# Mamba stage: three buffers for the convolved channels, and the output add placed behind the y steps on VectorE

### What does this kernel compute?

```python
def _expert(x, in_w, conv_w, conv_b, dt_bias, A_log, D_skip, norm_w, out_w):
    zxbcdt = x @ in_w
    z = zxbcdt[..., :D_INNER]                                  # 256
    xBC = zxbcdt[..., D_INNER:D_INNER + CONV_DIM]              # 512 channels
    dt = softplus(zxbcdt[..., -NHEADS:] + dt_bias)
    xBC = silu(sum(xp[:, k:k + T, :] * conv_w[:, k] for k in range(4)) + conv_b)
    xs, Bm, Cm = xBC[..., :256], xBC[..., 256:384], xBC[..., 384:]
    y = _ssd(xs * dt[..., None], dt * -exp(A_log), Bm, Cm)     # state-space scan
    y = (y + D_skip * xs) * silu(z)
    y = y * rsqrt(mean(y * y, -1) + 1e-05) * norm_w
    return y @ out_w
# out = sum over the 4 experts of softmax(x @ router_w)[e] * expert_e(x)
```

### What does the change do?

A third buffer for `xbc` lies in the memory of `xn`, which is idle in this loop; pass `pas` uses buffer `pas % 3`. Pieces start 13 steps ahead of unit 0 in place of 11, so that each piece is finished two steps earlier against the units. GpSimd's write of a piece waits for the mixing of the pass three back. On VectorE, the add of a unit moves from the start of step `t` (unit `t-7`) to behind `summed(t)` (unit `t-6`), which is ahead of the second tap.

```diff
-    PIECE = 11
+    PIECE = 13
...
+    third = k.xn[:, :, :].rearrange("p (b j) d -> p b (j d)", b=NB)
+
+    def channels(pas, blk):
+
+        return third[:, blk, :] if pas % 3 == 2 else xbc[:, pas % 3, blk, :]
...
-    steps = range(-PIECE, NU + CLOSE + 2)
+    steps = range(-PIECE, NU + CLOSE + 1)
...
-                inc(nc.tensor.matmul(bankCB, xbc[:, pas % 2, 2, cols], xbc[:, pas % 2, 3, cols], start=True, stop=True),
+                inc(nc.tensor.matmul(bankCB, channels(pas, 2)[:, cols], channels(pas, 3)[:, cols], start=True, stop=True),
                     b["cb"])
...
             for t in steps:
-                if ok(t - CLOSE - 1):
-                    add(t - CLOSE - 1)
                 if piece_of(t, 2) is not None:
                     tap(piece_of(t, 2), 2)
...
                 if ok(t):
                     summed(t)
+                if ok(t - CLOSE):
+                    add(t - CLOSE)
                 if piece_of(t, 1) is not None:
                     tap(piece_of(t, 1), 1)
...
                 wait(pool, a["sigmoid"], n + 1)
-                if pas >= 2:
-                    wait(pool, b["y"], (pas - 1) * NJ)
-                inc(G.tensor_tensor(xbc[:, pas % 2, blk, :], th[:, :], cv[:, n % 2, :], ALU.mult), a["silu"])
+                wait(pool, b["y"], (pas - 2) * NJ)
+                inc(G.tensor_tensor(channels(pas, blk), th[:, :], cv[:, n % 2, :], ALU.mult), a["silu"])
```

More of the change, by code:

```diff
@@ L1287, in open_unit @@
                 wait(pe, b["M"], u)
-                inc(nc.tensor.matmul(bankCB, xbc[:, pas % 2, 2, cols], xbc[:, pas % 2, 3, cols], start=True, stop=True),
+                inc(nc.tensor.matmul(bankCB, channels(pas, 2)[:, cols], channels(pas, 3)[:, cols], start=True, stop=True),
                     b["cb"])
                 for blk in range(3):
-                    ins = nc.tensor.transpose(bankX[:, blk * P:(blk + 1) * P], xbc[:, pas % 2, blk, cols], k.ident[:, :])
+                    ins = nc.tensor.transpose(bankX[:, blk * P:(blk + 1) * P], channels(pas, blk)[:, cols], k.ident[:, :])
                 inc(ins, b["x_turned"])
@@ L1310, in mix_unit @@
                 wait(pe, b["t2"], u)
-                nc.tensor.matmul(bankY[:, ZW:2 * ZW], xbc[:, pas % 2, 3, cols], state[:, e, :], start=True, stop=True)
+                nc.tensor.matmul(bankY[:, ZW:2 * ZW], channels(pas, 3)[:, cols], state[:, e, :], start=True, stop=True)
                 for h in range(MH):
@@ L1315, in mix_unit @@
                         blk = h // 2
-                        nc.tensor.matmul(bankY[:, blk * P:(blk + 1) * P], xbc[:, pas % 2, blk, cols],
+                        nc.tensor.matmul(bankY[:, blk * P:(blk + 1) * P], channels(pas, blk)[:, cols],
                                          m.diagD[:, e * 2 + blk, :], start=True, stop=False, skip_group_check=True)
```

### Where does the old version spend its time?

One profiled execution on the slowest core, in us unless ns is written; L12 is line 12 of the kernel. 1 busy time (PEld: TensorE's weight loads), 2 busy tenths in 40 slices (PEclk: granted clock), 3 DMA queues, 4 the chain that ended last, 5 costly groups with the idle time before them and its releaser, 6 DMA issues. The chain is left out here.

```text
span 2330.4 us, 38906 instructions
## 1 busy us (share of the span) xinstructions
PE 1774.1 (76%) x11182; PEld 1436.5 (62%) x11183; DVE 1356.5 (58%) x3442; ACT 826.6 (35%) x1791; POOL 996.3 (43%) x1144
## 2 busy tenths in 40 slices
PE   3989743888888888888896789833988389827883
PEld 3559731577777776777785459833876146626773
DVE  4445374767676767667754545467454634585455
ACT  1323212445445454444441223211554133204551
POOL 2017441455555555555552007611777100105773
PEclk9999855899999999999995899955999567658997
DMA  6001120000000000000004001150111200311114
GB/s 194 1 11 47 49 57 0 1 1 1 1 1 1 1 1 1 1 1 1 1 1 158 0 4 47 39 154 12 51 49 49 72 1 0 82 36 38 50 50 132
DMA packets 60844, 81.39 MB, mean 35 GB/s; under 512 B 24720, under 2 KB 30896, under 8 KB 60720
## 3 DMA queue, kind: packets, MB, share of 16 engines
q1 hardware_dynamic: 46640, 51.01, 7.0%
q0 software_dynamic: 14080, 28.86, 4.4%
HBM read 54.93 MB, written 24.90 MB: 34 GB/s over the span
## 5 line engine op out<-in xcount | busy, mean ns | idle before, releaser
L650 POOL DMA_INDIRECT rows_in<-xn_rows,slot_token x220 | 234.8, 1067 | 462.4 <-SPq L643 396.6
L656 POOL DMA_INDIRECT y_rows<-y,slot_row x220 | 217.1, 987 | 97.7 <-DVE y L781 45.5
L1426 DVE SCALAR_TENSOR_TENSOR cv<-ps,cw,cv 128x1021 f32<-128x1021 f32 (+2 forms) x192 | 244.8, 1275 | 12.2 <-ACT cv L1364 11.8
L684 PE MATMUL ps<-gT,w_slot 128*128 128x128 f32 x1760 | 248.7, 286 | 0.8 <-ACT gT L718 0.6
L1525 POOL TENSOR_TENSOR y<-t,sz 128x256 f32<-128x256 f32 x128 | 115.5, 903 | 307.5 <-DVE t L1462 307.5
L696 PE MATMUL ps<-w,inner_slot 128*128 x1760 | 237.8, 278 | 7.0 <-DVE y L787 4.8
L684 PEld LDWEIGHTS ps<-gT,w_slot 128*128 128x128 f32 x1760 | 219.8, 196 | 16.4 <-issue 5.4
L696 PEld LDWEIGHTS ps<-w,inner_slot 128*128 128x128 f32 x1760 | 213.7, 192 | 14.8 <-issue 12.5
L764 DVE TENSOR_TENSOR hb<-ps,b 128x512 f32<-128x512 f32 x142 | 98.2, 692 | 161.6 <-PE ps L684 160.9
L1503 POOL TENSOR_TENSOR xbc<-th,cv 128x1024 f32<-128x1024 f32 x64 | 150.9, 2358 | 67.7 <-DVE th L1431 67.7
L1269 PE MATMUL ps<-xnT,win 128*128 128x512 f32 x256 | 131.4, 638 | 25.5 <-DVE cv L1426 20.9
(11 more groups left out here) (246 smaller groups left out, 4163.2 us busy)
## 6 DMA issues: line engine op xcount, KB each, us to landing
w<-in_L_ffn_W SPq DMA_DIRECT2D x6, 2048.0 KB, 11.0
back<-y_rows SPq DMA_DIRECT2D x48, 256.0 KB, 5.4
xn_rows<-xn SPq DMA_DIRECT2D x32, 256.0 KB, 3.5
rows_in<-xn_rows,slot_token POOLq DMA_INDIRECT x220, 2.7
y_rows<-y,slot_row POOLq DMA_INDIRECT x220, 2.3
out_x<-x SPq DMA_DIRECT2D x8, 256.0 KB, 3.1
win<-in_L_attn_in_w SPq DMA_DIRECT2D x1, 1544.0 KB, 9.7
b<-in_L_ffn_b SPq DMA_DIRECT2D x2, 512.0 KB, 10.6
```

The costliest lines, as they stand in the source:

```text
L650: nc.gpsimd.indirect_dma_start(k.rows_in[:, q, :], None, k.xn_rows[:, :], bass.IndirectOffsetOnAxis(ap=k.slot_token[:, s:s + 1], axis=0)). ...
L656: nc.gpsimd.indirect_dma_start(kept, bass.IndirectOffsetOnAxis(ap=k.slot_row[:, s:s + 1], axis=0), k.y[:, s % RING, :], None).then_inc(sto ...
L684: ins = nc.tensor.matmul(h1[:, u, b * P:(b + 1) * P], w[:, b * P:(b + 1) * P], k.gT[:, r, :], start=True, stop=True)
L1426: inc(V.scalar_tensor_tensor(out, piece[:, 0:SEQ - back], m.cw[:, c, i:i + 1], out, ALU.mult, ALU.add), tap_done if i < 2 else a["conv"])
```

### How long did it take before?

| | |
|---|---|
| time, median of 3 runs | 2338.34 us (2332.91 to 2338.72) |
| profiled execution, time | 2332.17 us |
| its span in the profile | 2330.4 us |
| TensorE matmul busy, whole span | 1774.1 us (76%) |
| VectorE busy | 1356.5 us (58%) |
| GpSimd busy | 996.3 us (43%) |
| ScalarE busy | 826.6 us (35%) |
| Mamba loop, 600 to 800 us: PE / DVE / POOL / ACT busy | 176.0 / 138.0 / 108.7 / 96.0 us of 200 |
| granted clock of TensorE in that stretch | 0.96 |

### What did the forecast say?

The prediction took TensorE to bound the Mamba loop. Minus 54 (boundary holes), minus 24 (add) and plus 7 (extra piece) made about 71 us less than 2338, so 2267 us, range 2243 to 2294.

### Faster or slower?

Faster: a run takes 5.3% less time than it did.

| | before | after |
|---|---|---|
| time, median of 8 runs | 2333.5 us (2323.9 to 2338.7) | 2208.9 us (2204.3 to 2213.5) |
| profiled execution, time | 2332.2 us | 2215.8 us |
| ratio, 95% interval | | 0.9468 [0.9449, 0.9486] |

The account below looks back on a forecast made before the run.

Parts of the forecast that it names:

- 15 boundary holes: At 15 pass boundaries TensorE waits about 3.6 us for GpSimd's last product; pieces two steps earlier close it whole, minus 54 us.
- TensorE's wait for the add, mid-pass: TensorE waits 48 times for VectorE's add to leave the shared bank; the earlier add closes this 0.86 us hole, minus 24 us.
- extra piece ahead of unit 0, less the lighter end: One more piece before unit 0 costs 9.0 us; the last two units give back at least 1.9 us, net plus 7 us.
- VectorE's wait of 0.73 us: VectorE's wait for TensorE before its state add limits the moved add's gain to 48 x 0.73 = 35 us at most.
- The two terms: Closing the boundary holes (minus 54 us) and the earlier add (minus 24 us), simply summed in the forecast.
- The rival: Boundary hole only hides VectorE's backlog of taps; TensorE then waits elsewhere in the pass, giving 2345 us; slower had chance 0.03.

### Why the direction was right and the size wrong

The main cause of the gain: TensorE, which bounds the Mamba loop, had two kinds of holes. At each of the 15 pass boundaries it waited 3.6 us for GpSimd's product of the last piece, and three times in each pass it waited for VectorE's add before it could turn a unit (transpose its output). Both closed whole, and with the first kind went a fall of TensorE's clock behind each hole. TensorE was busy 176 of 200 us in mid-loop before and 200 of 200 after. The lead with its third buffer, alone, made the kernel 68 us faster; the moved add, alone, 41 us; both together 125 us. The forecast of 71 us less missed mainly two things: it gave the clock behind the boundary holes no price (28 to 30 us), and it capped the moved add at 35 us and counted 24, where it gave 44.

In the step lengths of the two traces the gain comes apart as follows.

| term | forecast us | found us |
|---|---|---|
| 15 boundary holes | -54 | 15 x 3.80 = -57 |
| TensorE's wait for the add, mid-pass | -24 (at most -35) | about 42 steps x 1.05 = -44 |
| the 15 steps behind a boundary (clock) | none | 121.4 - 91.7 = -30 |
| extra piece ahead of unit 0, less the lighter end | +7 | +9 at the start, -3 in pass 0 and the end: +6 |
| sum | -71 | -125 |

1. *The late last piece of a pass costs TensorE 3.6 us at each boundary, and two steps more of lead close the hole.* Right in mechanism and size. The step that ends a pass went from 8.31 to 4.51 us, 3.80 us less. It was the lead that closed it: with the third buffer and the old lead the step stayed at 8.30 us and the one time taken was 2339.7 beside 2335.6 us. The buffer is what lets the lead pay in full: with the lead of 13 and two buffers the kernel took 2287.3 us against 2268.3 with three, since GpSimd then stood 3.5 us a pass at its wait for the old buffer and made another step 1.7 us longer.

2. *A boundary hole is worth its own length.* The forecast never said this, but its sum took the hole at 3.6 us and put what lies behind it at nothing. This is the largest failure. The granted clock was 1.00 in the hole, but 0.80 in the first 1.6 us behind it, 0.54 in the next 3 us, near the lower level of 1.2 GHz (0.5), and then 1.00 again. With the hole filled by 15 matmuls of no use, the clock stayed at 1.00, the step behind it fell from 7.8 to 9.3 us down to 6.33 us, and the kernel became 30 us faster (ratio 0.9866 [0.9849, 0.9882]) with more work in it. So the clock is the cause of this term. The granted clock in mid-loop, 0.96 in the profile before, was a sign of it that the forecast did not use. The Trainium skill, "TensorE: Matmul & The Clock Gate", Part 1, says that the throttled clock is the default and that activity releases it; the rows agree as far as they go (0.54 behind a hole of 3.6 us, 1.00 in the same place with the hole filled).

3. *VectorE's wait of 0.73 us ahead of its state add caps what the earlier add can give, and afterwards VectorE's own queue sets the step.* Wrong: the step lost 1.05 us, and afterwards TensorE's queue sets it (busy 200 of 200 us, VectorE 178). TensorE's matmuls around the turn, before and then after:

```profile
840.90 0.39 PE L1299 MATMUL ps<-rows,pickA 128*128 128x128 bf16 x4
842.39 0.60 PE L1309 MATMUL ps<-Xw,XB 128*128 128x256 f32 x2
845.04 1.88 PE L1269 MATMUL ps<-xnT,win 128*128 128x512 f32 x4
```

```profile
705.24 0.39 PE L1304 MATMUL ps<-rows,pickA 128*128 128x128 bf16 x4
705.69 0.60 PE L1314 MATMUL ps<-Xw,XB 128*128 128x256 f32 x2
```

From the matmul ahead of the turn to the one behind it took 1.49 us before (840.90 to 842.39) and 0.45 us after, 1.04 us less. From there to the projection of the next piece took 2.65 us both times (842.39 to 845.04, 705.69 to 708.34). So what the turn waited passed whole to the projection. The printed idle time of 0.86 us was short of it too: the turn started 1.01 us sooner in its step. The slack of 0.73 us was read on an engine that is not the next link. VectorE's state add in the long step came 0.48 us sooner behind the one before it (5.49 us before, 5.01 after) with its wait gone, and held nobody. With the add moved ahead of the tap only in the steps that have a tap there, the long steps in mid-pass had the same 6.23 us as with it moved everywhere, so it was the one tap of 1.27 us that held TensorE.

4. *The two terms add up.* They give more than their sum: 68 + 41 = 109 us alone, 125 us together. With the lead alone, the step behind a boundary is 7.28 us: once the boundary hole is closed, the wait for the add opens in that step too (56 waits in 14 passes, 4 a pass, against 3). The moved add closes these as well, 1.05 us in each of about 14 passes, which is 15 us of the 16. For the same reason the 30 us of the clock do not come with the closed hole alone: of 7.8 to 9.3 us the step fell to 7.28 with the lead, and to 6.23 only with the add moved as well.

5. *The rival: the boundary hole hides a backlog of VectorE that comes out elsewhere.* It did not. With the lead and third buffer alone no step became longer in mid-pass, and with the whole change VectorE is busy 178 of 200 us and TensorE waits for it not once in passes 1 to 13.

### What carries over to other kernels?

A hole on the engine that bounds costs its length and what its clock does behind it: read the granted clock in short windows on both sides of the hole and add that to the price. What a closed wait is worth is read from the next link of the same engine's queue and from the distance of two starts a round apart; the slack of another engine caps it only if that engine is the next link. When a large hole closes, count the small waits again: those that it covered appear in the steps behind it.

### What did the runs show of the hardware?

Behind holes of the same 3.6 us, the first step took 7.8 to 8.0 us in eleven passes and 9.3 us in three (the last pass has no projection there and took 6.27), in a sequence that repeats every five passes: 7.77, 9.31, 8.00, 8.00, 7.98. The same code and the same hole cost 1.4 to 3.0 us of clock; with the hole filled the step was 6.33 us each time. Why the cost varies is open.

VectorE's addition of 1 to 128 x 1024 numbers took 0.69 us in the kernel before and 1.18 us (mean of 48) in mid-loop after, at no cost to the time, since TensorE was busy throughout. First VectorE and GpSimd before, then after:

```profile
845.97 0.69 DVE L1431 TENSOR_SCALAR th<-th 128x1024 f32<-128x1024 f32 x1
```

```profile
846.13 1.10 POOL L1525 TENSOR_TENSOR y<-t,sz 128x256 f32<-128x256 f32 x1 [1.33 <-DVE t L1462]
```

```profile
710.09 1.17 DVE L1436 TENSOR_SCALAR th<-th 128x1024 f32<-128x1024 f32 x1
```

```profile
709.99 0.72 POOL L1529 TENSOR_TENSOR y<-t,sz 128x256 f32<-128x256 f32 x1 [0.81 <-DVE t L1467]
710.67 1.06 POOL L1521 TENSOR_TENSOR carried<-state,cd 128x256 f32<-128x256 f32 x1
```

Before, VectorE's operation started 0.16 us ahead of GpSimd's product, and GpSimd's took 1.10 us in place of 0.73. After, the add in between lets GpSimd start 0.10 us ahead, and VectorE's takes 1.17; GpSimd's next one, which started while VectorE's ran, took 1.06 in place of 0.61 (its median). With the add left last in these steps VectorE's took 0.69 again (median of 64). The Trainium skill, "SBUF — State Buffer", section "Who interferes with whom", says that the two engines share a pair of ports, that VectorE in a mode that uses both ports contends for it, that `tensor_scalar` can enter such a mode, and that the first to issue has the pair for its whole instruction. The three durations agree: each late one was longer by 0.37, 0.48 and 0.45 us, where 0.53, 0.62 and 0.59 us were left of the other.
